# Three unread products in the waits of TensorE, in the linear attention stage of a fused network

## The edit

A helper `filler(n)` is added, which multiplies the centring matrix `cen` with the first n columns of `h5` into bank 4; nothing reads the result. It is called three times, twice with 512 and once with 256 columns. The wait ahead of the first small products asks for the second `kc` event where it asked for the first.

```diff
+            def filler(n):
+                mm(ps[:, cen_bank(3, 0), 0:n], cen, h5[:, 0:n])
+
-            pe.wait_ge(sem("kc"), 1)
+            pe.wait_ge(sem("kc"), 2)
             mm(ps[:, 0, 0:128], ww(r_tab, W3A, "wo3"), cen)
             mm(ps[:, 0, 128:129], cen, vv("bo3")).then_inc(sem("go"), 1)
+            filler(TILE)
             pe.wait_ge(sem("go_ev"), 1)
             pe.wait_ge(sem("kc"), 3)
             mm(ps[:, 1, 0:128], mlv, woc).then_inc(sem("go"), 1)
...
             pe.wait_ge(sem("kc_ones"), 1)
             key_values(0, range(8))
+            filler(TILE)
             key_out(0)
             query_out(0)
+            filler(TILE // 2)
             attend(0)
             attend(1)
             key_values(1, range(4))
```

## The program it belongs to

```python
def _galerkin(h, wq, bq, wk, bk, wv, bv, lnk_g, lnk_b, lnv_g, lnv_b, wo, bo):
    split = lambda t, w, b: (t @ w.T + b).reshape(Bx, N, HEADS, DH).transpose(0, 2, 1, 3)
    q, k, v = split(h, wq, bq), split(h, wk, bk), split(h, wv, bv)
    k = _ln(k, lnk_g[None, :, None, :], lnk_b[None, :, None, :])
    v = _ln(v, lnv_g[None, :, None, :], lnv_b[None, :, None, :])
    kv = jnp.einsum('bhnd,bhne->bhde', k, v) / N
    out = jnp.einsum('bhnd,bhde->bhne', q, kv)
    return out.transpose(0, 2, 1, 3).reshape(Bx, N, C) @ wo.T + bo
...
x = _ln(x, n2_g, n2_b)
h = x.reshape(Bx, Hx * Wx, C)
x = x + _galerkin(h, ...).reshape(Bx, Hx, Wx, C)
x = _ln(x, n3_g, n3_b)
h = jax.nn.gelu(x @ w_up.T + b_up, approximate=False)
x = x + h @ w_down.T + b_down
```

## Baseline

| | |
|---|---|
| time, median of 3 | 508.24 us (507.17 to 508.64) |
| the profiled execution, own time | 510.39 us |
| its span in the profile | 508.6 us |
| TensorE matmul busy | 477.5 us (94%) |
| VectorE busy | 372.8 us (73%) |
| ScalarE busy | 345.7 us (68%) |
| TensorE's share of the chain that ended last | 77% |
| mean granted clock of TensorE | 0.973 of full speed |

### One profiled run, no edit

The page is one execution under the profiler, slowest core; times in us unless marked ns, Lnnn a source line. Parts: engine busy times, 40 slices in busy tenths (PEclk is TensorE's granted clock), DMA queues, the critical chain, the costliest instruction groups (busy, mean ns, idle before and its releaser), DMA issues.

```text
span 508.6 us, 10578 instructions
## 1 busy us (share of the span) xinstructions
PE 477.5 (94%) x4066; PEld 266.4 (52%) x4066; DVE 372.8 (73%) x716; ACT 345.7 (68%) x668; POOL 109.7 (22%) x126
## 2 busy tenths in 40 slices
PE   5899999999899799999999999999999898898997
PEld 2576676566434233343333333336764676656885
DVE  1556765557868899879798999983656548748995
ACT  2688888978644478778788888992666436347442
POOL 4010000131367399330203000060460000000000
PEclk9999999999899789999999999999999999589999
DMA  8900000210001410023142000005000000000001
GB/s 270 424 25 2 1 3 1 58 28 2 1 0 30 75 24 2 3 43 63 26 77 50 2 2 3 2 2 217 1 3 1 2 1 0 0 2 0 21 23 41
DMA packets 7569, 19.47 MB, mean 38 GB/s; under 512 B 3168, under 2 KB 3296, under 8 KB 7136
## 3 DMA queue, kind: packets, MB, share of 16 engines
q1 hardware_dynamic: 7520, 18.81, 13.4%
HBM read 11.86 MB, written 1.05 MB: 25 GB/s over the span
## 4 chain that ended last, share of the span: by engine, by line
PE 77%; ACT 8%; DVE 7%; issue 4%; POOL 1%; DMA 1%; SPq 0%; ACTq 0%; POOLq 0%; DVEq 0%
PE ps L470 70%; PE ps L651 7%; DVE mx L1495 4%; ACT r_p L1172 1%; ACT r_p L1144 1%; ACT r_p L1146 1%; ACT r_p L1180 1%; ACT r_p L1328 1%; DMA xt<-in_xT 1%; POOL x L1937 1%; DVE r_p L1708 0%; DVE r_prt L1712 0%; POOL x L1915 0%; ACT r_prt L1306 0%; PE ps L1007 0%
## 5 line engine op out<-in xcount | busy, mean ns | idle before, releaser
L1495 DVE TENSOR_REDUCE mx<-ps 128x2 f32<-128x1024 f32 x128 | 153.5, 1217 | 14.1 <-PE ps L470 13.6
L1328 ACT ACTIVATE r_p<-ps 128x512 f32<-128x512 f32 x256 | 138.8, 598 | 26.0 <-PE ps L470 15.5
L470 PE MATMUL ps<-r_p,r_v 128*32 128x256 f32 (+3 forms) x1344 | 94.6, 367 | 0.8 <-ACT r_o L1332 0.7
L470 PE MATMUL ps<-stkr 57*128 57x512 f32 x384 | 82.1, 460 | 3.4 <-DVE mx L1495 2.1
L1579 DVE CUSTOM_DVE_ANT_0 r_p<-ps,r_tab 128x209 f32<-128x209 f32 (+1 forms) x128 | 45.0, 401 | 31.1 <-PE ps L470 31.1
L470 PEld LDWEIGHTS ps<-stkr 57*128 57x128 f32 x384 | 33.8, 190 | 55.2 <-ACT r_p L1328 32.9
L1172 ACT ACTIVATE r_p<-r_p,mx 128x209 f32<-128x209 f32 (+1 forms) x128 | 57.3, 485 | 6.5 <-DVE mx L1579 6.3
L470 PEld LDWEIGHTS ps<-r_p,r_v 128*32 128x32 f32 (+3 forms) x1344 | 28.2, 108 | 49.5 <-ACT r_p L1328 33.6
L651 PE MATMUL ps<-cst,r_p 128*95 128x128 f32 (+2 forms) x320 | 44.7, 280 | 3.1 <-ACT r_p L1172 1.6
L651 PEld LDWEIGHTS ps<-cst,r_p 128*95 128x95 f32 (+2 forms) x320 | 36.7, 150 | 18.3 <-ACT r_p L1172 8.1
L1180 ACT ACTIVATE r_p<-ps 95x512 f32<-95x512 f32 (+2 forms) x48 | 28.3, 589 | 10.7 <-PE ps L651 10.5
(11 more groups left out here) (208 smaller groups left out, 742.8 us busy)
## 6 DMA issues: line engine op xcount, KB each, us to landing
r_tab<-in_tab SPq DMA_DIRECT2D x4, 836.0 KB, 13.3
r_tab<-in_w SPq DMA_DIRECT2D x1, 2688.0 KB, 9.0
stkr<-nhi SPq DMA_DIRECT2D x32, 64.0 KB, 2.4
cst<-in_cst SPq DMA_DIRECT2D x1, 1252.5 KB, 18.1
r_tab<-in_tab SPq DMA_DIRECT2D x2, 532.0 KB, 6.9
r_tab<-in_tab SPq DMA_DIRECT2D x1, 1064.0 KB, 9.6
xt<-in_xT SPq DMA_DIRECT2D x4, 256.0 KB, 6.9
r_stk<-x SPq DMA_DIRECT2D x16, 64.0 KB, 2.0
```

The lines of the kernel that those rows point to most:

```text
L470: return nc.tensor.matmul(out, lhsT, rhs, start=start, stop=stop, **kw)
L1328: nc.scalar.activation(pa2[:, u % 12, :], ps[:, l2_bank(u), :], ACT.Exp).then_inc(sem("exp2"), 1)
L1495: v.tensor_reduce(mx[:, o:o + 2], ps[:, bank:bank + 2, :], AXIS.X, ALU.max).then_inc(sem("p1" if i % 8 < 7 or i // 8 >= POOLED else "p8"), 1)
```

## Expected

TensorE, slowed by its clock, was taken to be on the chain that ends last; savings of 1.7, 0.7, 1.6 and 0.8 sum to 4.8, less 0.5 for fillers: 4.3 of 508.24, or 504.0 us, range 503.0 to 508.6.

## Measured

New time over old: 0.9927, so faster.

The change made the kernel faster: 505.45 us in the median of 19 runs (503.11 to 508.25), against 508.89 us for the kernel before in 19 runs beside them (506.96 to 510.79). The ratio is 0.9927, with a 95% interval of 0.9912 to 0.9943.

What follows compares the result with a forecast made beforehand.

Steps and rivals of the forecast that it cites:

- four savings: Around the change, with TensorE's clock held: key-value blocks 1.7, chain to attention 0.7, attention 1.6, second image's blocks 0.8; sum 4.8 us.
- The eight key-value blocks: Ahead of the attention chain: 5.66 us would be 3.56 at full clock, less some 0.4 for VectorE's work: 1.7 saved.
- The chain from there to the attention: From the key-value blocks to the attention: loses perhaps 0.7 of its 3.9 us, as its products halve.
- The attention: Two wide products at half clock: 3.57 us until its successors start becomes 1.98, 1.6 saved.
- The four blocks of the second image: Key-value blocks of the second image: 2.66 us where at full clock 1.8, 0.8 saved.
- the return of the clock: TensorE's clock, at half from about 434, comes back at about 447.6 us, after the two wide attention products.
- fillers that push real products: In the three waits: 0.5 us taken off the 4.8 saved; at full clock all fillers fit, nearly.
- The tight one: Second filler, before the key output: about 0.99 us of dense product put into a wait of 0.93 us.
- The other side: Light blocks drop the clock anyway, perhaps a few us later; second and third fillers overrun on the chain: 509.3 us; slower 0.12.

## Afterwards

### Why the prediction was right, and where it was off

**Main cause.** The change works by the clock of TensorE. In the linear attention the kernel before makes light products (129 and 1 columns) between waits, and at 434.1 us its clock fell from 2.4 to 1.2 GHz for 13.7 us, in a stretch that lies on the chain that sets the end. Two unread products of 512 columns in waits at 430.6 and 436.2 us keep it at 2.4 GHz, and the stretch from the output-weight product to the first up product shrinks from 27.50 to 22.72 us. (With these two alone the kernel took 0.9933 of the time before, with all three 0.9927.) That it is the columns, or what goes with them, and not the filled idle time, was shown by narrow products in the same waits, busy at least as long: the clock fell as before, and the time was 1.0001 of the kernel before (0.9974 to 1.0028). Of 12 executions with narrow products none had a mean clock of 0.982 or more, of 19 of the changed kernel 15 had.

**The sum, term by term.** The prediction added four savings, at the speeds that such products had at full clock in the trace before. The eight key-value blocks should save 1.7 us: 2.1 of their own, less 0.4 for VectorE's other work in the way. From the first one's start to the last one's end they went from 5.67 to 3.70 us, and VectorE took up their sums 0.27 us behind that end where it had done so after 0.03. That is 1.97 less 0.24, or 1.73 saved. The chain from there to the attention should lose 0.7: it went from 3.86 to 3.13. The attention should save 1.6: from its start to that of its successors it went from 3.57 to 2.09, which is 1.48, as the next product now waits 0.1 us for VectorE's normed keys. The four blocks of the second image should save 0.8: they went from 2.66 to 1.81. With 0.09 from an earlier start of the blocks that is 4.88 us, and the second image's attention indeed starts 4.88 us earlier (454.43 to 449.55). (The prediction read the return of the clock in its trace as 447.6; its row gives 447.8, which changes nothing in the sum.)

**The fillers' own cost.** The prediction took off 0.5 us for fillers that push real products. That term was wrong: the waits still have 0.25, 0.18 and 0.21 us left behind the fillers, so they cost nothing while the clock is high. The tight one was the second, about 0.99 us of product by the prediction for a wait of 0.93. But that wait was read at half clock. With the blocks at full clock TensorE is done earlier and waits 1.14 us for VectorE, as the kernel with the first filler alone shows, and the filler takes 0.96 of it.

**The time.** 504.0 us were forecast, a gain of 4.2 on 508.24, and 505.45 measured, a gain of 3.4 on 508.89. Between the two profiled executions the gain is 4.9, so the four savings of 4.8 were right for the profile, and the step that was mis-sized is the last one, from one trace to the median. The 0.5 taken off for the fillers made up for a part of it by luck: without it the forecast would have been 503.4. The profiled execution of before took 510.39 us, 1.5 above its own median, so it probably had more to give than a typical run, though no other execution was profiled; and not each run of the changed kernel keeps its clock: 15 of 19 had a mean clock of 0.982 or more, and the two slowest, 507.93 and 508.25 us, had 0.976, as many runs of before had. Where in those two runs the clock fell was not recorded. The profile shows falls elsewhere too that the change doesn't touch (0.80 of full speed from 165 to 190 us in both profiles), and these differ from run to run (0.59 to 0.80 in the seven profiles).

**The other side.** The way to a slower kernel was that the clock falls all the same, a few microseconds later, and that the fillers then run at half speed on the chain, for 509.3 us. Half of this is real. With the first filler alone the clock fell 8.7 us after the stretch's start and not 3.8. But a filler at half clock was not a loss: with the second and third alone it overran its wait, and still the clock came back after 6.8 us and not 13.7, and the kernel took 507.49 us beside 508.9 of before (0.9970, 0.9943 to 0.9997). The prediction had not seen that the second filler can shorten a slow stretch that it can't prevent. How reliably is open: with the first filler alone 3.57 us of attention at half clock did not end the slow stretch.

The Trainium skill ("TensorE: Matmul & The Clock Gate", "A second HAM failure mode: psum-queue depth-cycling") describes a kernel whose short idle times between groups of matmuls made the clock swing. This case agrees that no long pause is needed (the longest wait before the fall was 1.21 us), and adds that the work between the waits counts as well.

### What to carry to other kernels

Where the granted clock falls in a stretch of light products that lies on the chain, compute what the stretch would take at the speed of its undisturbed twin (here the second image), and spend the engine's waits on wide unread products, each a little shorter than its wait; narrow ones did nothing here. Measure such a wait at full clock, as it can be longer there (1.14 us for 0.93). One filler may only put the fall off to the next sparse place, so look at the clock for 10 us behind the filler, and test each filler by itself: here two of three carried the whole gain. Take the size from several executions, as a single profiled execution was up to 3.1 us off the median of its kernel here.

### What the runs showed of the hardware

- With narrow fillers the clock fell to half after a stretch in which the profile shows TensorE busy for 3.40 of 3.56 us, with products of 1 to 129 columns. In the same stretch of the changed kernel, with one filler of 512 columns in it, 3.15 us were busy and the clock held. The profile's busy share did not tell whether the clock would hold.
- The other way round, 0.95 us of waits in the 2 us from 448 to 450 of the changed kernel, between dense products before and after, were followed by no fall.
- A slow stretch has no fixed length: it lasted 13.7 us in the kernel before, 13.6 with narrow fillers, 10.2 with the first filler alone, 6.8 with the other two, and 3.4 with all at half width. It did not simply end with dense work either: the clock came back 0.8 us behind a filler of 512 columns that took 1.84 us at half clock, but 5.95 us behind an attention of 3.57 us.
- The clock can fall or hold over the same code: from 128 to 132 us, which no edit touches, the granted clock was 0.58 to 0.79 in six profiles and 1.00 in that of the narrow fillers.
